# A channel sum moved from TensorE to VectorE, and scalings and a last mask divided anew between VectorE and GpSimd, in a four-layer network

**Profiler page.** How to read it: one execution, slowest core, us unless ns; L and a number is a source line. 1 busy time by engine, 2 the same in 40 slices (tenths; PEclk the granted TensorE clock), 3 DMA queues, 4 the chain that set the end, 5 groups by cost and what they waited for, 6 DMA issues and landing times.

```text
span 316.8 us, 5378 instructions
## 1 busy us (share of the span) xinstructions
PE 264.6 (84%) x1769; PEld 199.7 (63%) x1769; DVE 216.6 (68%) x591; ACT 169.3 (53%) x323; POOL 124.5 (39%) x159
## 2 busy tenths in 40 slices
PE   2788599999987896899899767989769879999970
PEld 1778255599956683455899447954259635579940
DVE  0569684569459788746693795348987896559655
ACT  2537568775415274686644253145456848875410
POOL 1300069400476000699407650099940018000476
PEclk9979989999997799999999999999998979999995
DMA  7500000000000000000000000000000000000006
GB/s 236 206 0 3 1 0 0 2 2 0 2 2 0 2 0 0 1 2 0 2 0 2 1 0 2 0 3 0 0 0 2 0 1 2 0 2 0 2 33 232
DMA packets 2758, 5.90 MB, mean 19 GB/s; under 512 B 304, under 2 KB 432, under 8 KB 2736
## 3 DMA queue, kind: packets, MB, share of 16 engines
q1 hardware_dynamic: 2448, 4.93, 4.2%
q10 hardware_dynamic: 288, 0.68, 0.6%
HBM read 3.51 MB, written 2.10 MB: 18 GB/s over the span
## 4 chain that ended last, share of the span: by engine, by line
PE 63%; DVE 17%; POOL 7%; issue 6%; ACT 4%; DMA 2%; POOLq 1%; SPq 0%; DVEq 0%; ACTq 0%
PE ps L930 17%; PE ps L971 7%; PE ps L911 7%; PE ps L995 6%; PE ps L979 4%; DVE stats L614 4%; PE ps L923 4%; PE ps L885 4%; DVE ab L783 3%; PE ps L989 3%; PE ps L1065 2%; DMA x<-x_grid 2%; PE ps L1001 2%; POOL strip_raw L431 2%; DVE x L787 2%
## 5 line engine op out<-in xcount | busy, mean ns | idle before, releaser
L930 PE MATMUL ps<-w_folded,square 64*128 64x320 f32 x384 | 66.1, 467 | 13.5 <-DVE ab L685 8.5
L484 ACT ACTIVATE gates<-ps 128x384 f32<-128x384 f32 x96 | 47.0, 491 | 26.9 <-PE ps L930 24.6
L685 DVE TENSOR_TENSOR ab<-ps,gates 128x256 f32<-128x256 f32 x96 | 40.3, 423 | 28.6 <-ACT gates L484 24.3
L930 PEld LDWEIGHTS ps<-w_folded,square 64*128 64x128 f32 x384 | 33.9, 190 | 37.6 <-DVE ab L685 20.6
L393 POOL TENSOR_TENSOR ab<-gates,rstd x22 | 29.1, 1361 | 65.4 <-DVEq L765 65.4
L359 POOL TENSOR_TENSOR newton<-var,rstd 128x48 f32<-128x48 f32 x9 | 3.8, 420 | 83.9 <-DVE rstd L582 83.5
L783 DVE TENSOR_TENSOR ab<-ps,ab 128x512 f32<-128x512 f32 x24 | 16.0, 679 | 20.5 <-PE ps L1001 20.5
L873 PE MATMUL ps<-params,x 128*128 128x128 f32 x96 | 18.3, 338 | 11.7 <-DMA params<-params_dram 4.9
L614 DVE BATCH_NORM_STATS2 stats<-strip_raw 128x6 f32<-128x512 f32 x32 | 20.6, 678 | 10.6 <-ACT strip_raw L466 10.6
L535 ACT ACTIVATE strip_raw<-ps x24 | 14.0, 597 | 24.4 <-PE ps L989 24.4
L995 PE MATMUL ps<-w_out_folded,strip_raw 128*128 128x128 f32 x192 | 26.0, 278 | 1.1 <-ACT strip_raw L535 1.1
(11 more groups left out here) (150 smaller groups left out, 527.8 us busy)
## 6 DMA issues: line engine op xcount, KB each, us to landing
x<-x_grid SPq DMA_DIRECT2D x8, 256.0 KB, 6.8
x_new_grid<-x SPq DMA_DIRECT2D x8, 256.0 KB, 2.0
params<-params_dram SPq DMA_DIRECT2D x1, 713.0 KB, 8.0
params<-params_dram ACTq DMA_DIRECT2D x1, 598.5 KB, 6.3
params<-params_dram ACTq DMA_DIRECT2D x1, 64.0 KB, 4.1
```

The lines of the kernel that those rows point to most:

```text
L484: act.activation(dst, src[:, 0:GATES, :, :], ACT.Sigmoid).then_inc(s["gated"], 1)
L685: dve.tensor_tensor(dst, lin[:, GATES:PROJ, :, :], gate, ALU.mult).then_inc(s["operands"], 1)
L930: last = pe.matmul(ps[:, set_bank(t) + b, 0:FOLDED], strip(z_strips, t)[rows, :], w_folded[rows, :], start=True, stop=True)
```

**Timings so far.**

| what | value |
|---|---|
| median of 3 runs | 318.07 us (317.82 to 320.46) |
| profiled execution | 318.62 us, its span 316.8 us |
| PE, DVE busy | 264.6 us (84%), 216.6 us (68%) |
| ACT, Pool busy | 169.3 us (53%), 124.5 us (39%) |
| chain that ended last, by engine | PE 63%, DVE 17%, Pool 7%, issue 6%, ACT 4% |
| of that chain, the extra sum matmuls (L979) | 4% |

**Reference program.**

```python
h = _layernorm(z, norm_in_w, norm_in_b)                      # over the 32 channels of a position
p = jnp.einsum('bijd,ed->bije', h, wp)
g = jax.nn.sigmoid(jnp.einsum('bijd,ed->bije', h, wg))
ab = p * g * mask[..., None]
a, b = jnp.split(ab, 2, axis=-1)
x = jnp.einsum('bikd,bjkd->bijd', a, b)                      # the product, per channel
x = _layernorm(x, norm_out_w, norm_out_b)                    # needs sum and sum of squares over channels
out = jnp.einsum('bijd,ed->bije', x, w_out)
gate = jax.nn.sigmoid(jnp.einsum('bijd,ed->bije', h, w_gate))
return out * gate                                            # x = x + this
```

**Modification.** In all three triangles DVE sums the values of 24 channels instead of 12, and PE 8 instead of 20; the sum of the sixth bank is taken and added after the first five. In layer 1 DVE scales groups 5 to 7 (after Pool's Newton steps), where Pool did. The masks of the last group are halved by channels: DVE takes the first 16 channels of a and of b, Pool the others; before, DVE took all of a and the first half of b.

```diff
@@ -26,12 +26,12 @@
 SCALAR_NORMED = (1, 4, 6)
 DIRECT = 2
 CHUNKS = ((0, 2), (2, 5), (5, 8))
-POOL_SCALED = {0: (5, 6, 7), 1: (5, 6, 7), 3: (5, 6, 7)}
+POOL_SCALED = {0: (5, 6, 7), 1: (), 3: (5, 6, 7)}
 Z_VECTOR = (0,)
 MOMENTS_LAG = 6
 GATE_VECTOR = {0: 0, 1: 1, 3: 1}
 POOL_ADDED = (3, 5, 7)
-SUMMED = 3
+SUMMED = 6
 SUM_BANK = 3
 LAST = GROUPS - 1
 CONST_ORDER = (0, 2, 4, 6, 1, 3, 5, 7)
@@ -197,6 +197,13 @@
             m = par("mask")[:, g * RPG:(g + 1) * RPG].unsqueeze(1).to_broadcast([128, channels, RPG])
             return engine.tensor_tensor(rows, rows, m, ALU.mult)
 
+        def mask_half(engine, g, half):
+
+            at = slice(half * CH // 2, (half + 1) * CH // 2)
+            rows = ab[:, :].rearrange("p (s c r) -> p s c r", s=2, r=SIDE)[:, :, at, g * RPG:(g + 1) * RPG]
+            m = par("mask")[:, g * RPG:(g + 1) * RPG].unsqueeze(1).unsqueeze(1).to_broadcast([128, 2, CH // 2, RPG])
+            return engine.tensor_tensor(rows, rows, m, ALU.mult)
+
 
         x_loaded = [sem(f"x_loaded{g}") for g in range(GROUPS)]
         params_loaded = [sem(f"params_loaded{n}") for n in range(len(PARAM_PARTS) - 1)]
@@ -372,7 +379,7 @@
                         if g + 1 < GROUPS:
                             mask_operands(pool, g, 0, 2 * CH).then_inc(masked, 1)
                         else:
-                            mask_operands(pool, g, CH + CH // 2, CH // 2).then_inc(masked, 1)
+                            mask_half(pool, g, 1).then_inc(masked, 1)
 
 
                 pool.wait_ge(weights_kept, TRIANGLES.index(n) + 1)
@@ -664,6 +671,8 @@
                 def scale(g):
                     if g in POOL_SCALED[n]:
                         return
+                    if g == CHUNKS[2][0]:
+                        dve.wait_ge(s["rstd_ready"], 1)
                     if g < DIRECT:
                         r = rstd[:, g * RPG:(g + 1) * RPG].unsqueeze(2).to_broadcast([128, RPG, CH])
                         dve.tensor_tensor(by_row(group(centred, g)), by_row(ps[:, g, :]), r, ALU.mult).then_inc(s["scaled"], 1)
@@ -719,7 +728,7 @@
                 if n == 1:
 
                     dve.wait_ge(s["operands"], SETS)
-                    mask_operands(dve, GROUPS - 1, 0, CH + CH // 2).then_inc(masked_last, 1)
+                    mask_half(dve, GROUPS - 1, 0).then_inc(masked_last, 1)
                 def part(i):
                     return part_sums[:, i * SIDE:(i + 1) * SIDE]
 
@@ -742,13 +751,17 @@
                     return dve.tensor_reduce(out.unsqueeze(2), parts, AX.X, ALU.add)
 
                 sum_, sum_sq = sums[:, 0:SIDE], sums[:, SIDE:2 * SIDE]
-                add_parts(sum_, GROUPS, GROUPS + SUMMED)
+                add_parts(sum_, GROUPS, GROUPS + early)
                 link(add_parts(sum_sq, 0, early))
                 for g in range(early, GROUPS - 1):
                     dve.wait_ge(s["tri_kept"], g + 1)
+                    if g < SUMMED:
+                        sum_channels(tri, g, g + 1, GROUPS + g)
                     last = sum_channels(tri_square, g, g + 1, g)
                 link(last)
                 for g in range(early, GROUPS - 1):
+                    if g < SUMMED:
+                        dve.tensor_tensor(sum_, sum_, part(GROUPS + g), ALU.add)
                     link(dve.tensor_tensor(sum_sq, sum_sq, part(g), ALU.add))
                 dve.wait_ge(s["tri_kept"], GROUPS)
                 link(sum_channels(tri_square, GROUPS - 1, GROUPS, GROUPS - 1))
```

**Effect.** The kernel now needs 1.5% more time.

The changed kernel took 322.94 us (median of 4 runs, 321.06 to 325.68) against 318.05 before: a ratio of 1.0149, 95% interval 1.0103 to 1.0196. Ratios leave out runs that took over 1.5% longer than the fastest of the same kernel. The profiled execution took 323.51 us, its span is 321.7 us.

A forecast was written before the change was run, and what follows sets the result against it. It took DVE's adds, held up by Pool's later gate scalings, to eat PE's 0.8 us: +1.3 over three triangles, layer 1 zero. 318.1 + 1.3, with some allowance for gaps, gave 319.2 us; range 316.6 to 320.9.

The forecast's parts named there:

- the 0.2 that it took off for gaps: Whole kernel: 318.1 + 1.3 was given as 319.2 us "with some allowance for gaps".
- this mechanism: Outputs: DVE's sum 2.4 us later moves Pool's gate scaling; with all operands in SBUF the engines exclude each other, delaying adds.
- PE's gain in the product: Each triangle's product: PE drops 2.7 us of matmuls but wins about 0.8 us at its fourth turn.
- the cost of the collisions: Each triangle's output: several adds held up some 0.6 us each, eating PE's 0.8; net +0.3 to +0.8 us, +1.3 in all.
- layer 1's loss: Layer 1's projection: three DVE scalings wait up to 2 us each among Pool's masks, a loss near 1.5 us.
- a gain of 1.5 us at the last mask: End of layer 1's masks: DVE's halved mask goes first, about 0.7 us instead of 2.4, a gain near 1.5.
- The strongest way to the other side: Adds fall between Pool's scalings, PE's 0.8 us is kept three times, the 1.5 mask gain survives: 314.5 us.

**Why the prediction was wrong: right mechanism, two terms too small, one left out.**

It forecast 319.2 us, a loss of about 1.1 with a range up to 320.9; the kernel took 322.94, a loss of 4.9. Its terms, 318.1 and 1.3, add up to 319.4; the 0.2 that it took off for gaps has no source and does not matter here.

**The main cause.** DVE's channel sum comes 2.5 us later, which slides Pool's gate scalings under DVE's adds to x, and the two engines hold each other up: the three product and output stages lost 2.55 of the 4.9 us, where the change would have gained 1.4 us in them without these collisions. The prediction named this mechanism: it said that DVE and Pool exclude each other, instruction by instruction, when all operands are in SBUF. In layer 0 four adds took 1.15 to 1.80 us instead of one of 1.82 and the rest at 0.67. With DVE's multiply leaving its result in PSUM and the adds reading it there, and nothing else changed, they took 0.68 each, the three stages were 2.6, 2.2 and 2.1 us shorter, and the changed kernel went from 322.94 to 315.03 us.

The Trainium skill, page "SBUF — State Buffer", section "SBUF: two separate sides", says that a DVE instruction with two inputs in SBUF and a GpSimd instruction that reads SBUF share a port pair under an exclusive lock, held for the whole instruction, while "the other fully blocks". The traces agree: before, an add asked for at 92.07 ended at 93.89, 0.56 us after Pool's scalings ended at 93.33.

**PE's gain in the product: held.** PE lost 2.7 us of summing matmuls, DVE's sum came 2.5 us later (forecast 2.4), and PE's turn of the bank that holds its own sum began 0.6 us earlier (forecast 0.8). With adds from PSUM in both kernels the change does save 0.56, 0.59 and 0.26 us in the three stages.

**The step that failed first, the cost of the collisions: mis-sized.** Forecast was a net loss of 0.3 to 0.8 us for each triangle, 1.3 in all; it was 0.87, 0.88 and 0.80, 2.55 in all. What the move to PSUM gave back is the size of the collisions: 2.6, 2.2 and 2.1 us a stage in the changed kernel, 1.2, 0.7 and 1.1 in the kernel before. The prediction counted adds that wait some 0.6 us each and let Pool end 2.4 us later. But each collision charges both engines: DVE waits for the rest of Pool's 1.25 us instruction, and Pool's next one then waits for DVE, about 0.46 us each time, so that eight scalings took 11.3 us instead of 10.0. Counted from the first matmul of the product Pool ended 3.9 us later, and its scalings met further adds.

**The second step that failed, layer 1's loss: half of what it is.** The prediction set a gain of 1.5 us at the last mask against a loss of 1.5 from scalings that wait for Pool's masks, a loss for which it gave no working. The gain came out at 1.7 (from the last operands to the product 2.60 us before, 0.88 after), the loss at 3.0: the scalings took 1.72, 2.29 and 2.29 us and PE waited 0.47, 1.26 and 1.27 behind them. The two later ones were asked for about 0.3 us after a 2.06 us mask of Pool had begun, so they took nearly the full mask plus their own 0.6. This moment isn't fixed: with layer 1's part of the change alone the third took 1.50 us and PE waited 2.2 in all. With the scalings moved to DVE in all three triangles, those of layer 0, where Pool is free, took at most 0.85 us and cost nothing, so it is the masks and not the work. Net the stage lost 1.37 us, where the prediction had zero.

**The granted clock: left out.** These two terms make 3.9 us. In the profiled pair the remaining 1 us is the net of two stages with the same work: layer 3's projection took 2.05 us longer, where PE's half clock, after the same wait of 2.37 us, lasted 6.8 us instead of 3.4, and layer 1's norm and centring took 0.94 less, as the clock was full there. The kernel before is steady in its times: of 21 runs on the second chip 18 took 317.7 to 318.8 us, the others 319.1, 320.0 and 326.7. Changed kernels are less so: the four runs of this one went from 321.06 us at a mean clock of 0.953 to 325.68 at 0.932. So I estimate that at a clock like the one before (0.954) the change costs 3 to 4 us (321.06 less 318.05, and the 3.9 of the two terms), and that the rest is where the falls of the clock lie. Why they last longer here was not tried and stays open.

The Trainium skill, page "TensorE: Matmul & The Clock Gate", section "What's actually happening", says of the warm-up that it is "run-variable". The mean clock over a whole execution varied here from run to run, from 0.932 to 0.953 for the same kernel; no run here singles out the warm-up at its start.

**The strongest way to the other side**, adds that fall between Pool's scalings and a mask gain that survives, did not happen. It named 314.5 us (its terms give 314.2), and the changed kernel reaches 315.03 once the adds cannot collide, but that is a coincidence: there the output stages are 1.7, 1.3 and 1.3 us shorter than in the kernel before, more than the 0.8 each that it kept, and the loss in layer 1 stays.

**What to carry to other kernels.**

When DVE and GpSimd both ran two-input elementwise work on SBUF, their busy times were not independent: moving work so that the two overlapped more cost both. Look for durations of the same instruction that differ (0.68 against 1.8 us here) and see what the other engine ran; keeping one operand of DVE's instruction in PSUM took the collision away and was worth 6.9 us in the three output stages here. Before taking work from a busy engine, ask what its new owner will be late for: PE gave up 2.7 us and could use 0.6.

**What was not expected of the hardware.**

A DVE instruction that was already waiting got in between two of Pool's instructions, even when Pool had more queued: in the changed kernel's three output stages the long adds but the last of each stage took 1.15 to 1.19 us, the rest of one Pool scaling and their own 0.6, never two scalings. The last took 1.8: it was asked for just as Pool began an instruction, and waited for all of it. Pool's next instruction then shows as longer, by about 0.46 us. In layer 1's masks, Pool's line (min/median/max in ns) has the normal 2062 and the lengthened 2517:

```profile
L198 POOL TENSOR_TENSOR ab<-ab,params x7: 2046/2062/2517, 133.3 to 149.7; 128x1024 f32<-128x1024 f32 x7
```

And the Pool instruction that holds DVE up need not be one of a long series: one multiplication of constants, 1.91 us, held up a single scaling of DVE in layer 3 when the scalings of all three triangles were on DVE; it took 1.56 us where its neighbours took 0.68.
